# A GroupNorm attention kernel: bias-vector products, value-operand packing and a GpSimd all-reduce placed elsewhere in the set-up

## The diff under test

The two bias-vector products (each 16 sets of 128x1 matmuls on TensorE) get other places: the first goes from the end of the set-up to just after the first weight product, ahead of the group mean; the second from between the second and third g products of batch 0 to the end of the set-up. Their PSUM banks are swapped. The value operands are packed in `st` and `ob` in place of `ob`, `res` and `xs_b`; their low parts are made on GpSimd rather than VectorE, the high parts earlier on ScalarE, and they are stored to DRAM earlier. ScalarE makes the last two weight high parts after all seven of the packed query-key operand, no longer between them. GpSimd's all-reduce of `gavg` in the set-up, whose result nothing uses, and the wait for it are gone.

```diff
-        U_BANK, O_BANK, NORM_BANK = 2, 6, 7
+        U_BANK, O_BANK, NORM_BANK = 6, 2, 7
-        pk_hi = [ob[:, 0:2, :], res[:, 0:2, :], xs_b[:, 0, :].rearrange("p (t c) -> p t c", t=2)]
-        pk_lo = [res[:, 2:4, :], ob[:, 2:4, :], xs_b[:, 1, :].rearrange("p (t c) -> p t c", t=2)]
+        pk_hi = [st[:, 0, :, :], st[:, 4, :, :], ob[:, 0:2, :]]
+        pk_lo = [st[:, 1, :, :], st[:, 5, :, :], ob[:, 2:4, :]]
...
@@ h_rest
             h_s2(dve, b)
+            if isinstance(b, int) and b == 0:
+                output_offset(dve)
...
@@ weight_product
+                    if pair == 1 and t == 0 and j == U_BANK - CT:
+                        pe.wait_ge(vec_out, 1)
...
@@ sp_setup
+            for k in range(3):
+                sp.wait_ge(pv_lod, k + 1)
+                for keep, w in zip(pv_keep, (pk_hi, pk_lo)):
+                    sp.dma_start(keep[...], w[k]).then_inc(pv_kept, 16)
             sp.wait_ge(wm_kept, 32)
+            sp.wait_ge(pv_kept, 6 * 16)
@@ pool_setup
             norm_coefs(pool, 0)
-
-            pool.wait_ge(consts, 4)
-            nc.gpsimd.partition_all_reduce(tot[:, 0, 0:P], gavg[:, :], P, RMAX).then_inc(changed, 1)
+            pool.wait_ge(pv_raw, 2)
+            pool.wait_ge(wm_lod, 7)
+            nc.gpsimd.tensor_tensor(pk_lo[2], pk_lo[1], pk_lo[0], ALU.subtract).then_inc(pv_sum, 1)
+            for k in range(3):
+                pool.wait_ge(pv_sum, 1)
+                pool.wait_ge(pv_hid, k + 1)
+                nc.gpsimd.tensor_tensor(pk_lo[k].bitcast(F32R), pk_lo[k], pk_hi[k], ALU.subtract).then_inc(pv_lod, 1)
@@ pe_setup
             weight_product(pe, 0)
+            pe.wait_ge(small_in, 4 * 16)
+            vector_product(pe, raw0, bq, U_BANK)
             pe.wait_ge(consts, 4)
             group_mean_mm(pe, 0, NORM_BANK)
             group_var_mm(pe, 0, NORM_BANK)
             weight_product(pe, 1)
-            pe.wait_ge(small_in, 4 * 16)
             pe.wait_ge(wm_lod, 7)
-            vector_product(pe, raw0, bq, U_BANK)
+            vector_product(pe, raw1, bv, O_BANK)
@@ act_setup
             for k, (p, src) in enumerate(WM_FROM):
-                if k == 3:
-                    weight_hi(act, 1, 2)
-                    weight_hi(act, 1, 3)
                 wait(act, wm_sum, k - 2)
                 nc.scalar.activation(wm_hi[:, p, :, :], src, ACT.Copy).then_inc(wm_hid, 1)
+            weight_hi(act, 1, 2)
+            weight_hi(act, 1, 3)
...
             act.wait_ge(wp_mm, CT)
+            act.wait_ge(vec_mm, 1)
             h_hi_half(act, 0, P1)
             h_hi_half(act, 0, P5)
             act.wait_ge(wp_mm, 2 * CT)
-            act.wait_ge(wm_lod, 7)
...
                 if p not in H_LATE:
                     h_hi_half(act, 0, p)
+            for k in range(2):
+                act.wait_ge(pv_raw, k + 1)
+                nc.scalar.activation(pk_hi[k].bitcast(F32R), pk_lo[k], ACT.Copy).then_inc(pv_hid, 1)
@@ dve_setup
             channel_means(dve, 0)
+            dve.wait_ge(vec_mm, 1)
+            nc.vector.tensor_copy(gbias[:, :], ps[:, U_BANK, 0:CT]).then_inc(vec_out, 1)
             group_deviation(dve, 0, NORM_BANK)
             rsqrt_seed(dve, 0, NORM_BANK)
+            dve.wait_ge(vec_out, 1)
+            nc.vector.tensor_tensor(tbias[:, :], gbias[:, 2:4], gbias[:, 0:2], ALU.subtract).then_inc(vec_out, 1)
...
             h_lo_half(dve, 0, P1)
-            dve.wait_ge(vec_mm, 1)
-            nc.vector.tensor_copy(gbias[:, :], ps[:, U_BANK, 0:CT]).then_inc(vec_out, 1)
-            dve.wait_ge(vec_out, 1)
-            nc.vector.tensor_tensor(tbias[:, :], gbias[:, 2:4], gbias[:, 0:2], ALU.subtract).then_inc(vec_out, 1)
             h_rest(dve, 0)
-            output_offset(dve)
@@ pe_batch
                 g_product(s, p)
-                if first and (s, p) == (0, P5):
-                    pe.wait_ge(pv_raw, 2)
-                    vector_product(pe, raw1, bv, O_BANK)
@@ act_batch, s_p7
+                if r == 0 and i == 0 and before is None:
+                    act.wait_ge(pv_kept, 6 * 16)
@@ act_batch, batch 0, after g_seed_u(0), g_p5_out(0) and the two late h_hi
-                for k in range(2):
-                    act.wait_ge(pv_raw, k + 1)
-                    if k == 1:
-                        act.wait_ge(h_sum, 4)
-                        act.wait_ge(h_lod, H_AT[P6])
-                    nc.scalar.activation(pk_hi[k].bitcast(F32R), pk_lo[k], ACT.Copy).then_inc(pv_hid, 1)
+                act.wait_ge(pv_sum, 1)
+                nc.scalar.activation(pk_hi[2].bitcast(F32R), pk_lo[2], ACT.Copy).then_inc(pv_hid, 1)
             g_seed_y(0)
...
@@ dve_batch: values_operands, with its four tensor_tensor, is gone
@@ pool_batch
             def max_over_partitions(ch):
-                if before is None and ch == 0:
-                    pool.wait_ge(changed, 1)
                 pool.wait_ge(maxed, at(b, 14, 11 if ch == 0 else 14))
@@ sp_batch: batch 0 loads the value operands right after its g products, as the others do
```

More of the change, by code:

```diff
@@ L157, in group_norm_attention @@
         w_in = [[sem(f"w_in{k}{t}") for t in range(CT)] for k in range(4)]
-        consts, changed = sem("consts"), sem("changed")
+        consts = sem("consts")
         ws_hid, ws_lod, ws_lod_pool = sem("ws_hid"), sem("ws_lod"), sem("ws_lod_pool")
@@ L421, in sp_setup @@
                 sp.dma_start(wm_keep[k], w[:, :, :, :].rearrange("p k t c -> p (k t c)").bitcast(F32)).then_inc(wm_kept, 16)
+            for k in range(3):
+                sp.wait_ge(pv_lod, k + 1)
+                for keep, w in zip(pv_keep, (pk_hi, pk_lo)):
+                    sp.dma_start(keep[:, 2 * k * C:2 * (k + 1) * C].rearrange("p (t c) -> p t c", t=2),
+                                 w[k]).then_inc(pv_kept, 16)
             sp.wait_ge(wm_kept, 32)
+            sp.wait_ge(pv_kept, 6 * 16)
         def pool_setup(pool):
@@ L521, in g_product @@
                     pe.wait_ge(o_ev, at(b, 2 * CT, O_EV[4 * s] - 2 * CT))
-                if p == P5 and first:
-                    pe.wait_ge(vec_out, 1 if s == 0 else 3)
+                if p == P5 and s == 0 and first:
+                    pe.wait_ge(vec_out, 3)
                 if p == P5 and not first:
@@ L753, in act_batch @@
             s_seed_y(0, 0)
-            if before is None:
-                act.wait_ge(pv_sum, 1)
-                nc.scalar.activation(pk_hi[2].bitcast(F32R), pk_lo[2], ACT.Copy).then_inc(pv_hid, 1)
             s_c11(0, 1)
@@ L855, in finish @@
                                                in1=res[:, j, :], op0=ALU.add, op1=ALU.add).then_inc(fin, 1)
[L857 to L866, removed]
             def s_c22(r, i):
@@ L967, in dve_batch @@
                     finish(0, j)
-            else:
-                values_operands(dve)
             running_max(0, 0, 1)
@@ L1079, in sp_batch @@
             lo, hi = slice(0, CH), slice(CH, N)
[L1081 to L1084, removed]
             if before is not None:
@@ L1088, in sp_batch @@
                 sp.dma_start(res[:, :, :], one_batch(xv, before, slice(0, CT), lo)).then_inc(res0_in, 16)
-            if before is not None:
-                load_values_operands()
+            sp.wait_ge(g_mm, at(b, GN, GN))
+            for k, w in enumerate((pv_hi, pv_lo)):
+                sp.dma_start(w[:, :, :].rearrange("p k c -> p (k c)").bitcast(F32), pv_keep[k]).then_inc(pv_in, 16)
             if before is not None:
@@ L1099, in sp_batch @@
             else:
[L1100 to L1105, removed]
+                sp.wait_ge(h_lod, HN)
             if nxt is not None:
```

## The computation

```python
h = _group_norm(x, gn_w, gn_b)                 # 32 groups, eps 1e-5
qkv = jnp.einsum('bchw,oc->bohw', h, qkv_w) + qkv_b[None, :, None, None]
q, k, v = jnp.split(qkv, 3, axis=1)            # each -> (B, N, C)
attn = jax.nn.softmax(jnp.einsum('bnc,bmc->bnm', q, k) * C ** -0.5, axis=-1)
h = jnp.einsum('bnm,bmc->bnc', attn, v)
h = jnp.einsum('bchw,oc->bohw', h, proj_w) + proj_b[None, :, None, None]
return x + h
```

## The kernel as it stood

| | before |
|---|---|
| median of 3 runs | 2019.43 us (2017.67 to 2022.66) |
| the profiled execution, its own time | 2017.67 us |
| its span in the profile | 2015.9 us |
| TensorE matmul busy | 2003.2 us (99%) |
| VectorE busy | 1631.0 us (81%) |
| ScalarE busy | 930.3 us (46%) |
| GpSimd busy | 345.5 us (17%) |
| mean granted TensorE clock | 0.997 |

### Its profile

How to read it: one execution, slowest core, us unless ns; L and a number is a source line. 1 busy time by engine, 2 the same in 40 slices (tenths; PEclk the granted TensorE clock), 3 DMA queues, 4 the chain that set the end, 5 groups by cost and what they waited for, 6 DMA issues and landing times.

```text
span 2015.9 us, 25726 instructions
## 1 busy us (share of the span) xinstructions
PE 2003.2 (99%) x8864; PEld 1659.7 (82%) x8864; DVE 1631.0 (81%) x2062; ACT 930.3 (46%) x1262; POOL 345.5 (17%) x321
## 2 busy tenths in 40 slices
PE   8999999999999999999999999999999999999999
PEld 6888888888888888888888888888888888888887
DVE  7697887978779688796978879787797887969777
ACT  6454444545345454444543445444454534545441
POOL 2040210302103030120402104021030210303001
PEclk9999999999999999999999999999999999999999
DMA  5422325134051431424223242331513305142131
GB/s 198 167 95 93 133 78 183 78 125 151 25 187 73 160 121 39 169 94 166 94 83 125 94 166 94 109 138 54 187 73 138 143 21 187 73 182 99 62 127 42
DMA packets 59160, 233.12 MB, mean 116 GB/s; under 512 B 3328, under 2 KB 3328, under 8 KB 50944
## 3 DMA queue, kind: packets, MB, share of 16 engines
q1 hardware_dynamic: 59008, 232.80, 31.5%
q0 software_dynamic: 128, 0.01, 0.0%
HBM read 192.43 MB, written 40.37 MB: 115 GB/s over the span
## 4 chain that ended last, share of the span: by engine, by line
PE 99%; DMA 1%; DVE 0%; SPq 0%; issue 0%
PE ps L351 33%; PE ps L352 33%; PE ps L353 33%; DMA xs_b<-in_x 1%; PE ps L399 0%; DVE bn L238 0%; SPq L376 0%; PE ps L266 0%; PE ps L246 0%; DVE xs_b L930 0%; DVE ps L926 0%; DVE dmean L253 0%; SPq L416 0%; DVE dsq L257 0%; DVE dvar L259 0%
## 5 line engine op out<-in xcount | busy, mean ns | idle before, releaser
L351 PE MATMUL ps<-pt_hi,v_hi 128*128 128x512 f32 x1024 | 398.3, 389 | 0.0
L352 PE MATMUL ps<-pt_lo,v_hi 128*128 128x512 f32 x1024 | 398.3, 389 | 0.0
L353 PE MATMUL ps<-pt_hi,v_lo 128*128 128x512 f32 x1024 | 398.3, 389 | 0.0
L351 PE MATMUL ps<-g_hi,h_hi 128*128 128x512 f32 x896 | 348.5, 389 | 0.0
L352 PE MATMUL ps<-g_lo,h_hi 128*128 128x512 f32 x896 | 348.5, 389 | 0.0
L353 PE MATMUL ps<-g_hi,h_lo 128*128 128x512 f32 x896 | 348.5, 389 | 0.0
L1063 POOL PARTITION_ALL_REDUCE tot<-acc x32 | 70.3, 2197 | 1285.4 <-DVE acc L893 1285.4
L353 PEld LDWEIGHTS ps<-pt_hi,v_lo 128*128 128x128 f32 x1024 | 192.3, 188 | 39.9
L351 PEld LDWEIGHTS ps<-pt_hi,v_hi 128*128 128x128 f32 x1024 | 192.3, 188 | 39.8
L352 PEld LDWEIGHTS ps<-pt_lo,v_hi 128*128 128x128 f32 x1024 | 192.3, 188 | 39.8
L893 DVE TENSOR_TENSOR acc<-acc,st 128x512 f32<-128x512 f32 x192 | 138.9, 723 | 86.2 <-ACT st L696 74.1
(11 more groups left out here) (125 smaller groups left out, 3165.6 us busy)
## 6 DMA issues: line engine op xcount, KB each, us to landing
res<-in_x SPq DMA_DIRECT2D x31, 1024.0 KB, 5.5
wm_hi<-wm_keep SPq DMA_DIRECT2D x15, 1792.0 KB, 7.5
wm_lo<-wm_keep SPq DMA_DIRECT2D x15, 1792.0 KB, 11.4
pv_hi<-pv_keep SPq DMA_DIRECT2D x16, 1536.0 KB, 6.4
pv_lo<-pv_keep SPq DMA_DIRECT2D x16, 1536.0 KB, 9.7
xs_b<-in_x SPq DMA_DIRECT2D x17, 1024.0 KB, 5.0
xs_a<-in_x SPq DMA_DIRECT2D x16, 1024.0 KB, 4.8
ob<-in_x SPq DMA_DIRECT2D x15, 1024.0 KB, 7.0
```

The lines of the kernel that those rows point to most:

```text
L351: nc.tensor.matmul(ps[:, bank, :], lh, rh, start=first, stop=False, skip_group_check=seeded)
L352: nc.tensor.matmul(ps[:, bank, :], lh, rl, start=False, stop=False, skip_group_check=seeded)
L353: return nc.tensor.matmul(ps[:, bank, :], ll, rh, start=False, stop=last, skip_group_check=seeded)
```

## Measured

The kernel now needs 0.55% more time.

| | before | after |
|---|---|---|
| median | 2018.55 us (2017.49 to 2022.66, 6 runs) | 2030.78 us (2028.48 to 2032.07, 6 runs) |
| ratio, 95% interval | | 1.0055 [1.0045, 1.0066] |
| profiled execution: time / span | 2017.67 / 2015.9 us | 2028.25 / 2026.5 us |
| granted clock, mean of the span | 0.997 | 0.995 |

A forecast was written before the change was run, and what follows sets the result against it. TensorE, busy for 99% of the span, was taken as the bound, so only its idle time or slowed clock counts. Set-up +1 us and GpSimd's pause +7 us sum to +8 us, 2027.5 us, range 2018.5 to 2033.

The forecast's parts named there:

- The pause of GpSimd: Ahead of batch 1's first maximum all-reduce: a code switch of 5.9 to 10.9 us idles TensorE 5 to 10 us; +7 us.
- The strongest way to no slowdown: Switch runs before the wait for the maximum, hidden in idle GpSimd; set-up nets out, 2019.5 us; within 0.3%: chance 0.32.
- The set-up: First product fills 1.3 us but delays the mean about 2.3 us; third g product at about 47 us; net +1 us, -2 to +4.
- VectorE's relief in batch 0: Batch 0: work taken off VectorE was held to be off the path, so no gain was counted.
- The low clock: Set-up, after the second vector product: clock 0.53 for 6.6 us, some 3 us lost, would move rather than go.

## Looking back

### Why the prediction was right, and where it missed

The forecast was slower, 2027.5 us in a range of 2018.5 to 2033; it is slower, at 2030.78 us against 2018.55 us, ratio 1.0055 [1.0045, 1.0066]. The main cause is the removal of one GpSimd operation in the set-up, an all-reduce whose result nothing reads. With that operation alone taken from the kernel before, it took 2027.50 us against 2018.40 us (ratio 1.0044 [1.0030, 1.0058]); with it alone put back in the changed kernel, the ratio fell from 1.0055 to 1.0020 [1.0009, 1.0030]. The rest is GpSimd's subtractions running beside VectorE's: with the all-reduce back and GpSimd's three low parts held until VectorE had made those of `h`, the time was that of before, 2018.71 us, ratio 0.9998 [0.9988, 1.0007].

**The pause of GpSimd, right in its place.** The prediction read a 5.90 us gap with no visible releaser ahead of the unused all-reduce, and 10.86 us ahead of a later one, as a switch of GpSimd's code, and expected it to move behind the last running maximum, where only 0.7 us of slack stood ahead of the group variance of batch 1. It did: the time from the group-mean matmul to the start of `vsum` grew from 4.87 us (105.80 to 110.67) to 11.32 us (107.68 to 119.00), and TensorE stood idle for 5.70 us. The wait was forecast as the pause of 5.9 to 10.9 us less that slack. The pause measured 7.9 us from the last maximum needed (105.33) to the all-reduce (113.20), where the kernel before took 0.19 us, and 1.2 us of the delay were hidden behind VectorE, which was still at the other maxima. Moving the all-reduce ahead of the coefficients, in the kernel before, showed that the pause isn't paid once but at a change between elementwise work and an all-reduce: 5.95 us one way, 7.13 us back, and the 5.7 us wait of TensorE again. That it is the loading of code is the prediction's reading; the runs show where the pause comes, not what it is. The Trainium skill, GPSIMD Engine Reference, section 2.1 Instruction dispatch, says that the first call of a freshly loaded GpSimd kernel costs about 6 us and that the profile has no instruction for it. The traces agree with their 5.90, 5.95 and 5.96 us ahead of the unused all-reduce, and show that it recurs, and is longer, ahead of the others: 7.7 to 7.9 us at the maxima of batch 0, and 9.7 to 10.9 us at its sums. Why its length differs is open.

**The size of that term, too small.** It was put at +7 us, with 1 or 2 us of it for the clock. Taking the all-reduce away cost 9.1 us of mean span: 5.3 us at full clock, which is the wait, and 3.8 us of low clock. In the changed kernel the matmuls after the idle time took 0.63 us instead of 0.39 us from 119.7 to 124.9 us; 5.2 us at half the clock are some 2.6 us lost, by estimate the larger part of that.

**The strongest way to no slowdown, refuted.** It held that the switch would run ahead of the wait for the maximum, in GpSimd's long idle time. GpSimd was idle from 56.6 us, the maxima were ready at about 105.3 us, and the all-reduce came at 113.20 us: the pause began only when the wait was over.

**The set-up, wrong in its steps.** It was put at +1 us within -2 to +4, and cost about 4 us (1.0020 with the all-reduce back), at the edge. The first vector product, ahead of the group mean, did fill the 1.3 us in which TensorE had waited for it. It was to delay the coefficients by 2.3 us; the mean came 1.2 us later (21.77 against 20.58 us), but the coefficients were ready at 28.76 us against 28.86 us. The kernel before had four of GpSimd's small steps, from 25.91 us on, beside VectorE's subtractions of two SBUF operands (25.76 to 28.25 us), and they took 0.52 to 0.59 us each; in the changed kernel these subtractions began at 28.01 us, and all steps but the last took 0.20 us. The third g product was forecast at about 47 us, behind ScalarE's seed; it started at 47.34 us, but the seed was ready at 45.45 us, the first two products ran at half the clock until 46.3 us, and the last thing waited for, for 0.26 us, was VectorE's low part. So in that profile the right number had the wrong cause, by luck. In two others, with the all-reduce put back and with the low parts later, the third product did wait 1.5 us for the seed, until 48.00 and 47.91 us; there ScalarE's queue had stood 3.0 us for a VectorE sum that GpSimd's subtraction slowed to 3.3 us.

What the set-up's term lacked is the slowing of VectorE by GpSimd. The prediction called VectorE's relief in batch 0 off the path, and no run shows a gain from it, but it put at nothing that the work now stood on GpSimd beside VectorE's low parts of `h`, which went from 1.22 us to 3.4 us each. The place of the second product wasn't what cost: with it back between the second and third g products, and the all-reduce back too, the ratio stayed at 1.0024 [1.0015, 1.0034]. The first product was not moved back alone; with both products in their new places the kernel with the all-reduce back and the low parts later was as fast as before.

**The low clock.** That it "moves rather than goes" was right for the set-up: 0.53 for 6.6 us before, 0.61 for 8 us after, both from the second vector product on, and there is a stretch at 0.50 behind the first as well, from 38 to 40 us before and from 23.5 to 28 us after. By the means of all executions 6.3 us were lost to the low clock before, and 6.7 us in the changed kernel with the all-reduce back and the low parts later.

What stays open is the exact split. The two causes, each taken from a comparison of its own, add up to about 13 us (9.1 and 3.8), and the mean spans differ by 12.0; the intervals hold both.

### What to carry to other kernels

Before an operation that looks useless is removed, look at the idle time ahead of it in the trace: where its reason is "issue", it may be paying there, in idle time, for something that the next of its kind would pay on the path. Work handed to another engine is not free because that engine is idle: here GpSimd's subtractions slowed VectorE's. Ask what VectorE runs at the same moment, and hold the work until VectorE is past its critical stretch. On a kernel whose TensorE is busy for 99%, find each wait with little slack first (here 0.7 us); an idle time of 5.5 us there cost 9 us, since a low clock followed.

### What the runs showed of the hardware

- GpSimd pauses between elementwise operations and an all-reduce over partitions: 5.80 to 5.99 us towards the unused all-reduce in the kernels that have it, 7.7 to 7.9 us towards the maxima of batch 0 where elementwise work was the last before them, 9.7 to 10.9 us towards the sums of batch 0. Ahead of the maxima it starts only when the wait in front of them is met, so idle time doesn't hide it. The way back took 7.13 us in the one place where nothing else was waited for; it starts at once behind the all-reduce, so a wait there does hide it.
- Two-operand float32 operations of 128x1024 elements on GpSimd and VectorE slow each other: VectorE's go from 1.22 us to between 3.2 and 3.4 us. GpSimd's take 2.4 us alone and up to 3.4 us in company. The one that starts first is slowed less: VectorE's sum took 1.23 us when it began 0.2 us ahead of GpSimd's subtraction, and 3.28 us when it began 0.5 us behind. The Trainium skill, GPSIMD Engine Reference, section 8 Key points, says that GpSimd shares its SBUF interfaces with VectorE and contends with VectorE instructions that have two SBUF inputs; the traces agree.
- The low clock behind a vector product (3.6 us of 128x1 matmuls) isn't certain. In the profile of the kernel before without the all-reduce, the granted clock stayed at 1.00 from 38 to 60 us, where the kernel before, with the same TensorE program, had 0.71 from 38 to 46 us and 0.53 from 46 to 52 us. Executions of one kernel differ by it: those of before ran from a span of 2012.1 us at a clock of 0.999 to 2020.5 us at 0.995, about 2010 us at full clock in both.
